# Filler products on TensorE in the last attention rounds and ahead of the first expert block

## The edit

`tile` splits its wait where the iteration is at least 13: once the bank is free, one product of an identity with 512 columns of the weight `wo` is written into it, and only then the inputs of the step are waited for. The step overwrites the result. This makes 36 products in iteration 13 and 13 in iteration 14. In the expert part 24 products of a zeroed bfloat16 tile are issued between the transposes of the block table and the wait for the table. A memset of that tile on VectorE comes ahead of its pipeline.

```diff
+        keep_busy, busy_made = sb(const, "keep_busy", [P, 512], BF16), sem("keep_busy_made")
...
-                    wait(pe, b, *before, *needs)
+                    if isinstance(b, int) and b + FURTHEST - AHEAD["tensor", name] >= B + 1:
+                        wait(pe, b, *before)
+                        filler(tile_of(name)[:, 0:512])
+                        wait(pe, b, *needs)
+                    else:
+                        wait(pe, b, *before, *needs)
                     return tile_of(name)
+
+                def filler(to):
+
+                    nc.tensor.matmul(to, identr[:], wo[:, 0, 0:2, :].rearrange("p c d -> p (c d)"), start=True, stop=True,
+                                     skip_group_check=True)
...
+                nc.vector.memset(keep_busy[:], 0.0).then_inc(busy_made, 1)
                 nc.vector.memset(padding[:], 0.0).then_inc(padding_made, 1)
...
+                pe.wait_ge(busy_made, 1)
                 pe.wait_ge(tables, TABLES - 1)
                 for k in range(2):
                     last = nc.tensor.transpose(psum[0][0:1, k * P:(k + 1) * P], table[:, k:k + 1], ident[:])
                 last.then_inc(turned, 1)
+                for n in range(24):
+                    nc.tensor.matmul(psum[1 + n % FC][:], keep_busy[:, 0:P], keep_busy[:], start=True, stop=True)
                 pe.wait_ge(tables, TABLES)
                 block_loop(pe, first, step)
```

## What the kernel has to compute

```python
x = x + xattn(layernorm(x), ctx, mask)             # q, k, v: 16 heads of 64; out @ Wo + bo
hs = layernorm(x)
Q = (hs @ q_w + q_b).reshape(B, S, 16, 16)[..., :8]
K = (hs @ k_w + k_b).reshape(B, S, 16, 8);  V = (hs @ v_w + v_b).reshape(B, S, 16, 8)
ao = softmax(Q K^T / sqrt(8)) V                    # per head
mla = concat(ao, 0) @ o_w + o_b
probs = softmax(mla @ router_w + router_b);  topw, topi = top_k(probs, 2)
h = gelu(mla @ w1[e] + b1[e]) @ w2[e] + b2[e]      # for the experts e of a token
x = x + hs + 0.3 * sum_e topw_e * h_e
```

## The kernel as it stood

| what | value |
|---|---|
| time, median of 3 runs | 1295.73 us (1295.57 to 1320.74) |
| the profiled execution: its own time | 1296.62 us |
| the profiled execution: its span | 1294.8 us |
| mean granted TensorE clock | 0.944 |
| TensorE busy (matmul) | 1151.4 us, 89% |
| VectorE, ScalarE, GpSimd busy | 64%, 54%, 28% |
| chain that ended last, share on TensorE | 67% |

### One profiled run, no edit

One profiled execution on the slowest core, in us unless ns is written; L12 is line 12 of the kernel. 1 busy time (PEld: TensorE's weight loads), 2 busy tenths in 40 slices (PEclk: granted clock), 3 DMA queues, 4 the chain that ended last, 5 costly groups with the idle time before them and its releaser, 6 DMA issues.

```text
span 1294.8 us, 30014 instructions
## 1 busy us (share of the span) xinstructions
PE 1151.4 (89%) x9660; PEld 916.8 (71%) x9660; DVE 824.1 (64%) x1887; ACT 705.2 (54%) x1954; POOL 368.6 (28%) x421
## 2 busy tenths in 40 slices
PE   3868999999999999999999999999873599999950
PEld 3557787877868778687787877878651488888850
DVE  2235766868567685776867768677552377667636
ACT  2225766657566575665757657576421365656530
POOL 0022214233142331423324233241311043444430
PEclk9979999999999999999999999999955799999985
DMA  8210001010010101101011010100001755555539
GB/s 258 95 48 20 18 4 38 2 35 14 22 35 0 35 6 29 35 0 35 4 31 35 0 35 2 33 25 2 26 17 46 269 155 160 168 152 150 151 115 359
DMA packets 61706, 86.31 MB, mean 67 GB/s; under 512 B 10201, under 2 KB 38753, under 8 KB 61473
## 3 DMA queue, kind: packets, MB, share of 16 engines
q1 hardware_dynamic: 49312, 62.06, 16.0%
q0 software_dynamic: 6848, 17.38, 3.8%
q10 hardware_dynamic: 5504, 6.33, 1.4%
HBM read 56.00 MB, written 29.74 MB: 66 GB/s over the span
## 4 chain that ended last, share of the span: by engine, by line
PE 67%; DMA 9%; DVE 5%; issue 5%; SPq 3%; ACT 2%; POOL 1%; ACTq 1%; DVEq 0%; POOLq 0%
PE bank L164 19%; DMA b_of_block<-b_scratch 7%; PE bank L708 5%; PE bank L728 5%; PE bank L820 5%; PE bank L716 4%; PE bank L682 3%; PE bank L781 3%; PE bank L804 3%; PE moe_bank L164 3%; PE bank L702 2%; PE bank L758 2%; PE bank L793 2%; DMA out<-total 2%; DVE fnegmax L1120 1%
## 5 line engine op out<-in xcount | busy, mean ns | idle before, releaser
L558 POOL TENSOR_TENSOR probs<-probs,invs 128x480 f32<-128x480 f32 x128 | 124.4, 988 | 380.2 <-DVE invs L1062 380.2
L921 ACT ACTIVATE probs<-bank,negmax 128x120 f32<-128x120 f32 x512 | 177.3, 375 | 7.4 <-DVE negmax L1056 6.0
L963 ACT ACTIVATE fprobs<-bank 128x1024 f32<-128x1024 f32 x128 | 127.5, 1025 | 70.8 <-PE bank L804 70.7
L1120 DVE TENSOR_REDUCE fnegmax<-bank 128x4 fp32r<-128x1024 f32 x128 | 155.9, 1219 | 7.6 <-PE bank L781 7.2
L164 PEld LDWEIGHTS moe_bank<-w_parts,gelu_parts 128*128 128x128 f32 x1104 | 137.7, 190 | 18.0 <-DVE gelu_parts L1559 10.3
L164 PE MATMUL moe_bank<-w_parts,gelu_parts 128*128 128x256 f32 x1104 | 146.6, 286 | 3.0 <-DVE gelu_parts L1559 0.6
L921 ACT ACTIVATION_READ_ACCUMULATOR probs<-bank,negmax 128x1 f32 x512 | 113.1, 221 | 0.0
L164 PE MATMUL bank<-xT,wq 128*128 128x256 f32 x768 | 108.4, 291 | 0.0
L1411 POOL DMA_INDIRECT experts_scratch<-expert_out,result_rows x92 | 92.5, 1006 | 31.2 <-issue 30.8
L164 PE MATMUL bank<-wo,outT 128*128 128x256 f32 x768 | 98.7, 284 | 0.7 <-DVE outT L1027 0.7
L164 PEld LDWEIGHTS bank<-xT,wq 128*128 128x128 f32 x768 | 96.0, 191 | 4.0
(11 more groups left out here) (233 smaller groups left out, 2313.2 us busy)
## 6 DMA issues: line engine op xcount, KB each, us to landing
w_raw<-in_L_ffn_w SPq DMA_DIRECT2D x23, 512.0 KB, 4.6
slots_in<-experts_scratch SPq DMA_DIRECT2D x16, 512.0 KB, 6.0
rows_in<-rows_scratch SPq DMA_DIRECT2D x23, 260.0 KB, 2.9
w_raw<-w_scratch SPq DMA_DIRECT2D x23, 256.0 KB, 4.1
w_raw_all<-in_L_ffn_w SPq DMA_DIRECT2D x4, 1024.0 KB, 15.9
x_in_tile<-in_x SPq DMA_DIRECT2D x16, 256.0 KB, 3.1
x_plus_bo<-in_x SPq DMA_DIRECT2D x16, 256.0 KB, 3.8
resid_scratch<-resid SPq DMA_DIRECT2D x16, 256.0 KB, 3.3
```

Of the source, the lines that this page charges most:

```text
L558: nc.gpsimd.tensor_tensor(at, at, invs[:, j].unsqueeze(2).to_broadcast([P, 4, T]), ALU.mult).then_inc(pool_x.sem, pool_x.one(f"probs{j}"))
L921: last = nc.scalar.activation(probs[:, g % 2, j % 2, k], tile_of(f"x:dots{g}")[:, at:at + T], ACT.Exp, bias=negmax[:, j, k:k + 1], accum_o ...
L963: nc.scalar.activation(fprobs[:, q:q + 2].rearrange("p h c s -> p (h c s)"), tile_of(f"f:st{p}")[:], ACT.Exp).then_inc(scalar_f.sem, scala ...
L1120: nc.vector.tensor_reduce(fneg[:, :, g, at:at + 33:32].rearrange("p c i -> p i c"), tile_of(f"f:sc{p}").rearrange("p (i c s) -> p i c s", ...
```

## Expected

TensorE at the half clock in the latent attention's last rounds was taken to set the end. A gain of 11 us, less 2 and 2 us of unhidden fillers, plus 2.5 us, gave 9.5 us: 1295.7 to about 1286 us, range 1277 to 1298.

## Measured

New time over old: 1.0192, so slower.

The kernel became slower: the ratio of the time after to the time before is 1.0192, 95% interval 1.0165 to 1.0219. The profiled execution took 1322.72 us with a span of 1320.9 us, where the kernel before took 1296.62 us with a span of 1294.8 us.

A forecast was written before the change was run, and what follows sets the result against it.

The forecast's parts named there:

- The latent attention's last rounds run at the half clock and set the end: From 940 to 980 us TensorE, busy for 29.4 of 40 us, is granted 0.50; routing and expert blocks wait for it.
- If the fillers hold the clock, 11 us are gained: In the latent attention's last rounds, TensorE's 29.4 us shrink by at most 14.7 us, of which 11 us is gained.
- A filler costs 0.26 us at the full clock and 0.43 us at the half clock: Price per 512-column product on TensorE, worked out from 24 products taking 3.09 us and 12 taking 5.11 us.
- Waits hide most of the fillers; some 4 us show: In the two filled rounds, unhidden fillers cost 2 us at the first round's start and perhaps 2 us later.
- The 24 ahead of the experts give 2.5 us: Before the experts, 24 fillers fit into a wait for the rows, so the first products start fast, gaining 2.5 us.
- The way to the other side: Two filled rounds: 49 too-thin fillers make 21 us, a third shows; the 24 delay rows 2 us; 1305 us, no own chance.

## Looking back

### Why the prediction was wrong

The prediction was 1286 us, a gain of 9.5 us; the kernel lost about 2%. The main cause: the 49 fillers are TensorE work in the last two rounds of the latent attention, the waits there took up only a quarter of the added work, and the fillers did not bring the full clock for it. These rounds grew from 74.7 to 98.9 us; with the same waits and no filler they took 74.9 us.

- *The latent attention's last rounds run at the half clock and set the end.* Right. VectorE and ScalarE wait for TensorE there: over the execution VectorE sat idle for 19.8 us ahead of its maxima, 7.6 before, ended by a TensorE product. But TensorE has waits of its own as well; before the change it was busy for 50.6 of the 74.7 us.
- *If the fillers hold the clock, 11 us are gained.* This step failed first. That one filler per step holds the clock was assumed; nothing in the kernel before shows it. With the fillers the clock fell at about 942 us in place of 934, and then read 0.50 up to about 1006 us, although TensorE was busy for 38.12 of the 40 us from 960 to 1000. With three fillers per step the clock fell as well but came back inside the stretch, and the rounds took still longer, 105.9 us; even a part of them that ran wholly at the full clock took 15.0 us, where it had taken 14.65 us without fillers at the half clock. What is shown is that these fillers do not pay; whether a cheaper way to hold the clock would, was not tried.
- *A filler costs 0.26 us at the full clock and 0.43 us at the half clock.* Mis-sized. It costs 0.42 and 0.72 us from start to start. The durations had been read from rows of like products, in which the next weights are loaded while a product runs (from 930 to 932 us products and weight loads were both busy all the time); a single filler between products of other shapes adds a weight load that nothing hides. The fillers' weight loads had a median of 287 ns. With 64 columns in place of 512 a filler still took 0.35 us at the half clock, and in a row of three the second and third cost 0.43 us each: 0.43 us of columns and 0.29 us for the load. The Trainium skill, in "TensorE: Matmul & The Clock Gate", section "The mechanism" of the packing of small matmuls, says that a weight load overlaps a running product only where the row groups differ. The 0.29 us agree with that, as a filler uses all 128 rows and its neighbours 32 rows of their own each; the rows of three do not, for there the second and third load were hidden behind a product of the same 128 rows, and the measurement decides. Why a load hides in the one place and not in the other stays open.
- *Waits hide most of the fillers; some 4 us show.* Wrong. TensorE's busy time in the two rounds grew by 32.3 us, its idle time shrank by 8.2 us, and 24.2 us showed. In the first round's stretch 37 fillers added 19.86 us, 0.54 us each on average; from 970 to 990 us TensorE had no idle time in the windows that could hide one. In the second, with long waits for ScalarE and VectorE, 12 fillers added 4.31 us, 0.36 us each. The fillers also cost their neighbours something: twelve of the 32-row `QK` products in a row took 1.22 us at the half clock, and with fillers between them each four took 0.72 us.
- *The 24 ahead of the experts give 2.5 us.* They fit into the wait, as forecast: the experts' first products began 10.6 us after the block table's transposes, 10.9 before. They also raised the clock to 1.00 while they ran, but TensorE then waited for the weights' split, and the clock was back at 0.50 as the first products started or soon after. The first 12 took 4.57 us with the whole change and 4.56 with the 24 alone, against 5.11, 4.89 and 4.42 us in three kernels without the 24, so no gain is shown there; from the block table to the end it is 288.5 us, against 287.6 before.
- *The way to the other side: one filler per step is too thin to hold the clock, a third of 21 us shows, 1305 us.* This came nearest, with too small a price: the two rounds grew by 24.2 us, more than the 21 us that all 49 were thought to last at the half clock. That the clock was not held is shown; that thinness is the reason is not, as three fillers per step lost it too before they had it back.

The Trainium skill says, in "TensorE: Matmul & The Clock Gate", section "What's actually happening", that the gate sets the clock by how busy TensorE was of late. The trace agrees for dense products (the 24 brought the clock to 1.00), but if busy is read off the profile's busy share, the 38.12 of 40 us at 0.50 speak against it, and the measurement decides.

### What to carry to other kernels

A filler that is to keep TensorE's clock up is free only as far as a wait takes it up; here the waits took up 8.2 of 32.3 us. Where the engine is already busy at the half clock, the rest is added to the path, so count a filler at its price between its real neighbours, by starts, with a weight load of its own, and not at the price of a product in a row of like ones. Read the granted clock itself to see whether it helped, and have the real work begin right behind the fillers: here the clock that 24 products had raised was lost again over a wait of 3.14 us.

### What the runs showed of the hardware

- TensorE can be busy for 38 of 40 us, by the profile, and be granted 0.50 throughout, where 32-row products alternate with single 128-row fillers of 512 columns. Which property of the stream keeps the clock down was not isolated.
- The clock fell with no long idle time ahead of it: in the kernel after, the longest idle of TensorE in the 15 us before the fall at about 942 us was 1.36 us.
- With the 24 bfloat16 products alone, begun at 1031.55 us, the clock was at 1.00 from about 1035.5 us and back at 0.50 from about 1042.4 us, just as the wait of 3.14 us ended.
- The second and third of like fillers in a row cost 0.43 us at the half clock, the first 0.72 us, though each loads its weights (147 loads for 147 fillers).
- Twelve 32-row products in a row took 1.22 us at the half clock; four of them behind a 128-row filler took 0.72 us from start to start.
